# Queries ahead in the cross-attention of layers 0 and 1, Newton steps on GpSimd, and a reordered job list at the layer borders

### What does this kernel compute?

```python
# layer 0: D=128, 16 heads of 8 channels
x = x + attention(ln1(x), ln1(x), causal) @ proj_w + proj_b
x = x + attention(ln2(x), ctx)            @ out_w  + out_b
x = x + gelu(ln3(x) @ mlp1_w + mlp1_b)    @ mlp2_w + mlp2_b
# layer 1: the same heads; no self-attention
a = attention(x, ctx) @ Wo + bo
x = x + a + gelu(ln(a) @ W1 + b1) @ W2 + b2
# layers 2 and 3: 16 heads of 64 channels
x = x + attention(ln1(x), ln1(x)) @ wo1 + bo1
x = x + attention(ln2(x), ctx)    @ wo2 + bo2
u, gate = split(ln3(x) @ ff_w1 + ff_b1)
x = x + (u * gelu(gate)) @ ff_w2 + ff_b2
# every ln: (x - mean) / sqrt(var + eps) * g + b over the 128 channels
```

### What was edited?

In `quad_cross` the keys and queries of the quad three ahead stand ahead of the projection. For five of the norms (`ROOTS`) VectorE makes the statistics and the seed, and GpSimd the three Newton steps (four operations a step); the scaling on VectorE waits for them, and the places of these LR, LZ and LNT jobs move. At the border to layer 2 the values of the first pair come first, the last norm of layer 1 is taken apart with two M jobs inside it, and QK and HI of the second pair stand ahead of the MLP's output; at the border to layer 3 T, QK and HI stand ahead of V. The sums of the last pair of self-attention (DSUM, DEN, ON, O) and the norm after it stand one or two steps earlier in the cross-attention of layers 2 and 3. The diff, with unchanged lines cut:

```diff
--- before.py
+++ after.py
@@ -111,6 +111,9 @@
 SLOTTED = ("LNT", "AK", "AQ", "AV", "AM", "AT", "AX", "QK", "V", "M", "T", "DEN", "KV", "G", "U", "S", "F", "OUT")
 
 QUAD_FIRST = (0, 16, 20)
+
+
+ROOTS = ((0, 2, 1), (0, 3, 0), (0, 3, 1), (1, 3, 0), (2, 1, 0))
 
 
 def deep_order():
@@ -298,12 +301,12 @@
             split(g + 2)
         if g + 1 < ASTEPS:
             turn(g + 1)
+        if ask_next:
+            key(g + 3)
+            query(g + 3)
         if not first:
             project(g - 1)
         extra("mid")
-        if ask_next:
-            key(g + 3)
-            query(g + 3)
         weigh(g, 0)
         extra("end")
 
@@ -361,10 +364,10 @@
         5: {"start": [("LZ", 0, 2, 0)], "mid": [("LNT", 0, 2, 0)], "end": [("AV", 1, 0)]},
         6: {"mid": [("AV", 2, 0)]},
         7: {"end": [("AK", 1, 2), ("AQ", 1, 2)]},
-        8: {"mid": [("AA", 0, 1), ("LS", 0, 2, 1)]},
-        9: {"start": [("LR", 0, 2, 1)], "mid": [("LZ", 0, 2, 1), ("LNT", 0, 2, 1)]},
-        12: {"mid": [("AA", 1, 0), ("LS", 0, 3, 0)], "end": [("LR", 0, 3, 0)]},
-        13: {"start": [("LZ", 0, 3, 0), ("LNT", 0, 3, 0)], "mid": [("F", 0, 0, 0)], "end": [("F", 0, 1, 0)]},
+        8: {"mid": [("AA", 0, 1), ("LS", 0, 2, 1), ("LR", 0, 2, 1)]},
+        9: {"start": [("LZ", 0, 2, 1), ("LNT", 0, 2, 1)]},
+        12: {"mid": [("AA", 1, 0), ("LS", 0, 3, 0), ("LR", 0, 3, 0)]},
+        13: {"start": [("LZ", 0, 3, 0)], "mid": [("LNT", 0, 3, 0), ("F", 0, 0, 0)], "end": [("F", 0, 1, 0)]},
         14: {"mid": [("OUT", 0, 0)]},
         15: {"end": [("LS", 0, 3, 1)]},
         16: {"start": [("LR", 0, 3, 1)], "mid": [("LZ", 0, 3, 1)], "end": [("LNT", 0, 3, 1)]},
@@ -373,7 +376,7 @@
         19: {"end": [("LS", 1, 3, 0)]},
         20: {"start": [("LR", 1, 3, 0)], "mid": [("LZ", 1, 3, 0)], "end": [("LNT", 1, 3, 0)]},
         21: {"start": [("F", 1, 0, 0)], "end": [("F", 1, 1, 0)]},
-        22: {"start": [("OUT", 1, 0)], "mid": [("LS", 2, 1, 0)], "end": [("LR", 2, 1, 0)]},
+        22: {"start": [("OUT", 1, 0)], "mid": [("LS", 2, 1, 0), ("LR", 2, 1, 0)]},
         23: {"start": [("LZ", 2, 1, 0)], "mid": [("LNT", 2, 1, 0)]},
     }
     for g in range(ASTEPS):
@@ -384,21 +387,23 @@
     divide(23)
     open_layer(2)
     project(23)
+    put("V", 2, 0)
     put("AA", 2, 1)
-    norm(1, 3, 1)
+    put("LS", 1, 3, 1)
     put("M", 2, 0, 0)
     put("M", 2, 0, 1)
-    put("V", 2, 0)
+    put("LR", 1, 3, 1)
+    put("LZ", 1, 3, 1)
+    put("M", 2, 0, 2)
     put("LNT", 1, 3, 1)
-    put("M", 2, 0, 2)
     put("M", 2, 0, 3)
     put("F", 1, 0, 1)
     put("T", 2, 0)
     put("F", 1, 1, 1)
+    put("QK", 2, 1)
+    put("HI", 2, 1)
     put("OUT", 1, 1)
     for layer in LAYERS:
-        put("QK", layer, 1)
-        put("HI", layer, 1)
         for s in range(STEPS):
             beside = {}
             if s == 0:
@@ -427,20 +432,19 @@
             cross_step(layer, k)
             if k == 0:
                 put("TAKE", layer, STEPS - 1)
+                put("DSUM", layer, STEPS - 1)
             if k == 1:
                 put("O", layer, STEPS - 2)
-                put("DSUM", layer, STEPS - 1)
-            if k == 3:
                 put("DEN", layer, STEPS - 1)
                 put("ON", layer, STEPS - 1)
-            if k == 4:
+            if k == 3:
                 put("O", layer, STEPS - 1)
                 put("XA", layer, 1)
                 put("LS", layer, 2, 1)
-            if k == 5:
+            if k == 4:
                 put("LR", layer, 2, 1)
                 put("LZ", layer, 2, 1)
-            if k == 7:
+            if k == 6:
                 put("LNT", layer, 2, 1)
             if k == 11:
                 put("XA", layer, 2)
@@ -472,8 +476,10 @@
                 put("M", layer + 1, 0, t)
         put("OUT", layer, 1)
         if more:
+            put("T", layer + 1, 0)
+            put("QK", layer + 1, 1)
+            put("HI", layer + 1, 1)
             put("V", layer + 1, 0)
-            put("T", layer + 1, 0)
     return jobs
 
 
@@ -509,6 +515,10 @@
 
     def st_count(self, what, layer, i, u=0):
         return self.st_use[what, layer, i, u] + 1
+
+    def on_pool(self, layer, norm, b):
+
+        return (layer, norm, b) in ROOTS
 
     def weighed(self, g):
 
@@ -709,7 +719,7 @@
         att_added = sem("att_added")
         hi_done = sem("hi_done")
         deep_ready = sem("deep_ready")
-        ln_done = sem("ln_done")
+        ln_done, seeded, rooted, pool_vec = sem("ln_done"), sem("seeded"), sem("rooted"), sem("pool_vec")
         row_added = sem("row_added")
         h_split = sem("h_split")
         st2_full = sem("st2_full")
@@ -893,6 +903,26 @@
                     one = total
                 pool.tensor_tensor(total, one, probs2[:, u], ALU.add).then_inc(pair_added, 1)
 
+            pool_steps = [0]
+
+            def link(ins):
+
+                pool_steps[0] += 1
+                ins.then_inc(pool_vec, 1)
+                pool.wait_ge(pool_vec, pool_steps[0])
+
+            def norm_root(layer, norm, b):
+                pool.wait_ge(seeded, ROOTS.index((layer, norm, b)) + 1)
+                v, y, square, cube = var_e[:, b, :], newton[:, b, 0, :], newton[:, b, 1, :], newton[:, b, 2, :]
+                for i in range(3):
+                    link(pool.tensor_tensor(square, y, y, ALU.mult))
+                    link(pool.tensor_tensor(cube, square, v, ALU.mult))
+                    link(pool.tensor_scalar(cube, cube, -0.5, 1.5, ALU.mult, ALU.add))
+                    ins = pool.tensor_tensor(y, cube, y, ALU.mult)
+                    if i < 2:
+                        link(ins)
+                ins.then_inc(rooted, 1)
+
             def add_bias(layer, norm, b):
                 name = "l%d%s" % (layer, ("sao", "cao", "b2")[norm - 1])
                 mine = x_res[:, b * QT:(b + 1) * QT, :]
@@ -920,6 +950,8 @@
             for what, layer, i, u in deep.jobs:
                 if what == "SC":
                     add_units(layer, i, u)
+                elif what == "LR" and deep.on_pool(layer, i, u):
+                    norm_root(layer, i, u)
                 elif what == "LZ":
                     add_bias(layer, i, u)
                 elif what == "ON":
@@ -1543,12 +1575,15 @@
                     ins = dve.bn_aggr(mv[:, t, :], stats[:, t, :])
                 link(ins)
 
+            def norm_seed(b):
+                v = var_e[:, b, :]
+                link(dve.tensor_scalar(v, mv[:, b * QT:(b + 1) * QT, 1], EPS, None, ALU.add))
+                link(dve.tensor_scalar(seed[:, b, :], v.bitcast(I32), 1, None, ALU.logical_shift_right))
+                return dve.tensor_scalar(newton[:, b, 0, :].bitcast(I32), seed[:, b, :], -1.0, 1597463007.0, ALU.mult, ALU.add)
+
             def norm_root(b):
-                mine = slice(b * QT, (b + 1) * QT)
                 v, y, half_y, cube = var_e[:, b, :], newton[:, b, 0, :], newton[:, b, 1, :], newton[:, b, 2, :]
-                link(dve.tensor_scalar(v, mv[:, mine, 1], EPS, None, ALU.add))
-                link(dve.tensor_scalar(seed[:, b, :], v.bitcast(I32), 1, None, ALU.logical_shift_right))
-                link(dve.tensor_scalar(y.bitcast(I32), seed[:, b, :], -1.0, 1597463007.0, ALU.mult, ALU.add))
+                link(norm_seed(b))
                 for _ in range(3):
                     link(dve.scalar_tensor_tensor(half_y, y, -0.5, v, ALU.mult, ALU.mult))
                     link(dve.tensor_tensor(cube, half_y, y, ALU.mult))
@@ -1701,9 +1736,13 @@
                     it = deep.items.get(job)
                     if what == "LS":
                         norm_stats(layer, i, u)
-                    elif what == "LR":
+                        if deep.on_pool(layer, i, u):
+                            norm_seed(u).then_inc(seeded, 1)
+                    elif what == "LR" and not deep.on_pool(layer, i, u):
                         norm_root(u)
                     elif what == "LZ":
+                        if deep.on_pool(layer, i, u):
+                            dve.wait_ge(rooted, ROOTS.index((layer, i, u)) + 1)
                         norm_apply(layer, u)
                     elif what == "LNT" and i == 2 and layer > 1:
                         dst = slice(u * T, (u + 1) * T)
```

### Where does the old version spend its time?

How to read it: one execution, slowest core, us unless ns; L and a number is a source line. 1 busy time by engine, 2 the same in 40 slices (tenths; PEclk the granted TensorE clock), 3 DMA queues, 4 the chain that set the end, 5 groups by cost and what they waited for, 6 DMA issues and landing times.

```text
span 1056.7 us, 13850 instructions
## 1 busy us (share of the span) xinstructions
PE 916.8 (87%) x5276; PEld 553.8 (52%) x5276; DVE 667.2 (63%) x1204; ACT 462.6 (44%) x629; POOL 371.4 (35%) x264
## 2 busy tenths in 40 slices
PE   5998986778786899999999778889999999997786
PEld 2556643344453455554555467554555555555774
DVE  6778755565654666657656588547665676656863
ACT  5454452355432544454444324234455444443341
POOL 2242210000000465545445534106654645545330
PEclk9899996899887999999999979889999999998899
DMA  6000001003000200000000050000000000000000
GB/s 215 11 21 21 14 7 34 0 7 102 15 1 1 70 1 1 1 2 1 1 1 1 1 150 1 1 1 1 1 1 2 1 1 1 1 2 1 1 1 20
DMA packets 14301, 18.73 MB, mean 18 GB/s; under 512 B 1851, under 2 KB 11164, under 8 KB 14108
## 3 DMA queue, kind: packets, MB, share of 16 engines
q1 hardware_dynamic: 14236, 17.85, 5.6%
HBM read 14.58 MB, written 0.52 MB: 14 GB/s over the span
## 4 chain that ended last, share of the span: by engine, by line
PE 67%; DVE 23%; ACT 5%; issue 4%; POOL 1%; DVEq 0%; POOLq 0%
PE st L1013 11%; PE oacc L1029 11%; PE work L970 5%; PE work L987 4%; PE work L1291 3%; PE work L977 3%; PE oacc L1050 3%; PE oacc L1268 3%; DVE mneg L1664 2%; DVE mneg L1719 2%; PE oacc L1280 2%; PE work L1098 2%; PE oacc L1120 2%; DVE peak L1598 2%; PE work L1134 2%
## 5 line engine op out<-in xcount | busy, mean ns | idle before, releaser
L1719 DVE TENSOR_REDUCE mneg<-work 128x2 f32<-128x1024 f32 x128 | 156.0, 1222 | 99.9 <-PE work L987 99.6
L1395 ACT ACTIVATE probs<-st 128x1024 f32<-128x1024 f32 x128 | 131.0, 1023 | 97.3 <-PE st L1013 97.3
L894 POOL TENSOR_TENSOR psum<-psum,probs 128x1024 f32<-128x1024 f32 x64 | 151.0, 2359 | 63.5 <-ACT probs L1395 59.5
L894 POOL TENSOR_TENSOR psum<-probs 128x1024 f32<-128x1024 f32 x32 | 76.3, 2383 | 205.7 <-ACT probs L1395 205.7
L1029 PE MATMUL oacc<-probs,v 128*64 128x512 f32 x512 | 137.4, 615 | 0.0
L905 POOL TENSOR_TENSOR x_res<-x_res,rows 128x512 f32<-128x512 f32 x20 | 25.8, 1289 | 184.7 <-DVE z L1560 178.3
L1715 DVE TENSOR_TENSOR lo<-work,hi 128x1024 fp32r<-128x1024 f32 x32 | 39.2, 1225 | 72.9 <-ACT hi L1464 72.8
L1664 DVE TENSOR_REDUCE mneg<-work 128x8 f32<-128x616 f32 (+4 forms) x55 | 50.9, 943 | 33.6 <-PE work L1204 21.8
L987 PE MATMUL work<-hi 64*128 64x512 f32 x256 | 65.3, 506 | 6.9 <-DVE lo L1715 5.2
L970 PE MATMUL work<-hT,wa 128*128 128x512 f32 x128 | 65.1, 632 | 0.6 <-DVE rden L1589 0.2
L1013 PE MATMUL st<-hi 64*128 64x512 f32 x256 | 59.9, 459 | 4.0 <-ACT probs L1395 3.7
(11 more groups left out here) (226 smaller groups left out, 1901.2 us busy)
## 6 DMA issues: line engine op xcount, KB each, us to landing
kp<-k SPq DMA_DIRECT2D x32, 64.0 KB, 2.0
wa<-wts_in SPq DMA_DIRECT2D x2, 832.0 KB, 6.5
wb<-wts_in SPq DMA_DIRECT2D x1, 1344.0 KB, 11.6
rows<-rows_in SPq DMA_DIRECT2D x1, 896.0 KB, 6.6
w_l3m<-wts_in SPq DMA_DIRECT2D x1, 768.0 KB, 4.4
w_l2m<-wts_in SPq DMA_DIRECT2D x1, 768.0 KB, 4.1
ks<-k SPq DMA_DIRECT2D x32, 19.5 KB, 1.8
x_res<-x_in SPq DMA_DIRECT2D x2, 256.0 KB, 4.1
```

Source lines behind the costliest of these rows:

```text
L894: pool.tensor_tensor(total, one, probs2[:, u], ALU.add).then_inc(pair_added, 1)
L1395: act.activation(probs2[:, u], st[:, :, :], ACT.Exp, scale=HB ** -0.5).then_inc(st2_taken, 1)
L1719: dve.tensor_reduce(mneg[:, u, 0:HB + 1:HB], w[:, :, :], AX.X, ALU.max, negate=True).then_inc(work_free[it.slot], 1)
```

### How long did it take before?

| what | value |
|---|---|
| time, median of 3 | 1053.07 us (1052.98 to 1054.78) |
| profiled execution, own time | 1058.51 us |
| its span in the trace | 1056.7 us |
| TensorE (PE) busy | 916.8 us, 87% |
| VectorE (DVE) busy | 667.2 us, 63% |
| ScalarE (ACT) busy | 462.6 us, 44% |
| GpSimd (POOL) busy | 371.4 us, 35% |
| chain that ended last | PE 67%, DVE 23%, ACT 5%, issue 4%, POOL 1% |

### What did the forecast say?

It took a PE-DVE chain, neither engine full, to bound cross-attention of layers 0 and 1, and DVE that of layers 2 and 3. Terms 6 + 6 + 3 + 3 = 18 us, taken as 16: 1037 us, range 1029 to 1046.

### Did it help?

The edit saved 2.6% of the run time.

The changed kernel takes 1026.1 us (median of 4, 1024.28 to 1027.8) against 1053.91 us before (median of 4, 1052.98 to 1054.78): ratio 0.9736, 95% interval 0.9716 to 0.9756, 27.8 us less. The forecast was 1037 us, range 1029 to 1046. Measured again on another chip the changed kernel took 1028.0 us beside 1054.4 us, ratio 0.9773 (0.9751 to 0.9796; the two medians divided give 0.9750). The profiled executions lie further apart than the medians: spans of 1056.7 and 1024.1 us, since the one of before, 1058.51 us, lies above its own median.

The account below looks back on a forecast made before the run.

Parts of the forecast that it names:

- The 2 us that the forecast took off its sum of 18: Whole kernel: some of the 18 us falls on waits that another engine ends anyway, so 16 us was taken.
- The sums of the last pair: Cross-attention of layers 2 and 3: earlier sums win only part of DVE's idling, 1.5 us a layer, 3 us.
- The queries ahead: Cross-attention of layers 0 and 1: query fits into PE's wait for the division, seven steps of 1.0 us, 6 us left.
- The Newton steps on GpSimd: Five norms, layers 0 and 1: up to 1.8 us each off DVE, 9 us, less 3 us for waiting scalings: 6 us.
- The clock: Cross-attention of layers 0 and 1: more gain if PE's shrinking idle gaps lift the granted clock of 0.80; no size given.
- The borders: Borders to layers 2 and 3: QK fills a 1.45 us wait, earlier largest scores and exponential; 3 us together.
- The rival: Five norms: GpSimd operations near 1 us, a root 12 us, holding DVE's scaling; 23 us slower, 1076 us; chance slower 0.04.

### Why was the prediction wrong?

The direction was right, and the time fell 27.8 us where 16 us were forecast; it lies under the range of 1029 to 1046 us. The main cause of the measured outcome is that the chain between VectorE and TensorE got shorter in the three cross-attentions: in the traces by 20.1 us in that of layers 0 and 1 (164.1 to 144.0), and by 4.7 and 4.4 us in those of layers 2 and 3. With both parts of the change in layers 0 and 1 undone that stretch took 163.1 us again; with the early sums, norm and transpose in layers 2 and 3 undone, their cross-attentions took 5.5 and 5.4 us longer.

Two things made it more than forecast. The work on the last pair and the norm after it, put at 3 us, was worth about 9. And TensorE's granted clock, for which the sum had no number, was worth about 7 of the 20.1 us: with nothing changed but useless products in two of TensorE's waits, the stretch of the kernel before took 157.2 us, at the granted clock of the changed kernel (0.97 instead of 0.87). The other 13.2 us, between 157.2 and 144.0 at the same mean clock, are close to the 12 forecast for the queries and the Newton steps. The split is not exact, as each filling delayed the transpose behind it by 1.2 us. The 2 us that the forecast took off its sum of 18, for waits that another engine ends, went the wrong way.

**The sums of the last pair, 3 us forecast, 9.1 us between the traces of before and after, 10.9 when undone: the step that failed most clearly.** The forecast said that VectorE is the limit there, that its work stays the same, and that "the earlier sums win only part of such idling: 1.5 us a layer". VectorE's work did stay nearly the same, 49.9 us before and 48.8 after in layer 2. But there VectorE's waits, from just ahead of that norm's statistics onward, were 0.73, 1.18, 2.00 and 1.19 us before the change and 0.96 us after it, 4.1 us less. The forecast saw the wait of 2.00 us and not what made it: TensorE had stood 4.53 us for the second batch's normalised input and then ran the scores at 0.46 us a product instead of 0.30. More than half of this hung on the place of one transpose: with the sums put back late and only the transpose kept one step early, 3.4 and 3.0 of the 5.5 and 5.4 us were there again, the early sums and norm were worth the other 2.1 and 2.5 us, and the kernel took 1023.5 us, no slower than the whole change. The early sums and statistics cost something too: standing among the first units of cross-attention, they made the fifth 2.5 us later (14.9 us after the first instead of 12.5), and this was paid back. How much of the 9 us is the clock is open: filling the wait ahead of these scores in the kernel before overran it by 1.5 us and won nothing in sum.

**The queries ahead, 6 us forecast, 5.0 measured in the trace: right.** With the queries alone behind the projection again, the stretch took 149.0 us, where four traces with them ahead gave 144.0 to 145.9, so the loss is 3.1 to 5.0 us. A step went from 7.09 to 6.22 us, 0.87 us, where about 0.86 were counted. The medians do not resolve it: that kernel took 1029.9 us, 29.0 us less than the kernel before beside it. TensorE was busy 3.3 us longer in the stretch with the same products, so some of the 5.0 us is the clock.

**The Newton steps on GpSimd, 6 us forecast, 8.7 to 13.2 measured in the traces.** The forecast took 9 us off VectorE and 3 us for scalings that wait for GpSimd. The waits came as forecast (3.3 us in all), in part by luck, since a root took 3.3 us where 4.6 us were counted, and VectorE's work in the stretch fell by 7.7 us. But the stretch was 13.2 us longer with the steps back at their old places (11.3 against the second trace of the change) and 8.7 us longer with them back at the new ones (10.6 against the first), and TensorE was busy 5.6 and 4.0 us longer with the same products; with the old places its granted clock was 0.80 instead of 0.97 from 150 to 200 us. The medians show less, 4.7 us for the engine alone and 7.7 to 9.6 us with the places. Against the kernel before beside them, though, the gain fell by only 4.6 us with the old places. In the traces the term was mis-sized by leaving the clock out of it; the prediction named the clock as a chance of more and put no number on it.

**The clock, tested by itself.** The kernel before, with useless products put into four waits of TensorE and nothing else changed, was 0.2% faster (ratio 0.9976, 0.9954 to 0.9998), and its stretch in layers 0 and 1 was 6.9 us shorter in the trace. Where TensorE had waited 3.93 us for a norm, it ran at half its rate for the next 15 us (a query at 2.07 us instead of 1.02); with the wait filled the query took 1.12 us, at the full level of 2.4 GHz. The Trainium skill puts it this way in "TensorE: Matmul & The Clock Gate", Part 1, under "What's actually happening": "the default state is throttled, and activity releases the throttle". The trace agrees: with activity in the wait the low level did not follow. So the clock is part of the gain, and not the whole.

**The borders, 3 us forecast, 4.6 us in the first two traces.** They were not undone on the chip, so this is read from traces alone. From the last division of layer 1's cross-attention to the ninth exponential of layer 2 the old order took 61.4 us in two traces, the new one 56.4 to 58.9 in eight, so 2.5 to 5.0 us are won there. From the last largest scores of layer 2's cross-attention to the ninth exponential of layer 3 the old order took 79.4 and 83.0 us, the new one 78.1 us in four traces and 81.0 to 82.5 in four, so the 2.0 us read there lie within the scatter. The second pair's QK fills the wait of 1.45 us, and the first exponential of layer 3 starts 2.0 us after its scores do, instead of 2.5 us, as its table is loaded 0.8 us after the scores start instead of 1.2.

**The rival, 23 us slower:** it needed small operations of 1 us on GpSimd. They take 0.20 us, 0.28 us with the link. So the engine that is slower by the operation cost only 1.5 us a root, and the scaling waited for it at three of the five norms, 3.3 us in all.

**What stays open.** The medians give the parts less than the traces do. With both parts in layers 0 and 1 undone the stretch was 17.2 to 19.1 us longer in the trace and the median 10.4 to 12.4 us higher (against the two measurements of the change), but the gain over the kernel before beside it fell by only 6.0 to 7.4 us; with the sums, the norm and the transpose undone it was 10.9 us in the trace, 8.6 to 10.5 in the median and 4.1 to 5.5 in the gain. The kernel before itself had medians of 1053.9 to 1058.9 us, so differences of 5 us between medians cannot be settled by these runs, and what each part is worth to the whole kernel is shown only roughly. Where traces of the same order differ is at the borders: the two self-attentions of layers 2 and 3 repeat within 0.5 us in all ten traces (222.2 to 222.6 us each), the border to layer 3 does not (78.1 or 81.0 to 82.5 us).

### What carries over to other kernels?

Where a chain alternates between TensorE and VectorE, price a wait of several microseconds on TensorE by what the products behind it take, and not by its own length alone: look whether the rows after it are at the long duration of their form. A cheap cure can be to move one job that another engine must follow up, here a transpose worth 3.4 and 3.0 us, one step ahead, so that TensorE's own work lies between it and its use. Small dependent operations of a norm can pay on an idle engine when the consumer stands a step away, even if that engine is slower by the operation: here five roots of 3.27 us instead of 1.77 us made the stretch 8.7 us shorter.

### What did the runs show of the hardware that was not expected?

- One kernel's executions on one chip spread over 1022.35 to 1030.92 us with the mean granted clock from 0.971 to 0.960; the kernel before spread over 1050.77 to 1060.22 us on another. Differences of some 5 us between kernels are better read in a stretch of the trace; the stretch of layers 0 and 1 repeated within 2 us where its order was the same.
- With 9.9 us of useless products in two waits of TensorE, its mean granted clock over that stretch rose from 0.87 to 0.97, and the stretch became 6.9 us shorter.
- After a wait of 3.93 us TensorE ran 15 us at the low level in the kernel before; after a wait of 3.16 us in the changed kernel only some 4 us (159.3 to 163).
- One float32 product of 128x512 leaves two matmul records and takes 0.9 us when repeated with the same weights (12 records, 5.32 us).
- An operation on a tile of 128 x 4 is mostly fixed cost: 161 to 163 ns on VectorE, where a scaling of 128 x 128 takes 342 ns. The Trainium skill has about 156 ns for VectorE's dispatch of one instruction in "GPSIMD Engine Reference", under "Reconciling with measured numbers"; the trace agrees. On GpSimd the same tile takes 198 ns.
- Twelve dependent operations on a tile of 128 x 4 take 3.27 us on GpSimd and nine take 1.77 us on VectorE, 0.28 and 0.20 us each with the semaphore between them.
